# Looking up eight of the last tile's tables on TensorE instead of gathering them

## The chip, the cores and the metric

One core of a Trainium2 chip runs the kernel. The metric is the device time of one execution in microseconds (us), as the median of several runs; lower is better. The core has a matrix engine (TensorE, PE in the profile), a vector engine (VectorE, DVE), a scalar engine (ScalarE, ACT), GpSimd (POOL), which here issues gathers, and SyncE (SP), which here issues the other DMAs.

## The reference

A recommendation model's interaction and top network, for a batch of 2048 rows. 26 embedding tables of 1000 to 125000 rows, each row 128 numbers in float32, are indexed by `ids` (2048 x 26). With the dense input that makes 27 features a row of the batch; all 351 products between pairs of them go, with the dense input, through a network of three layers.

```python
e = stack([tbl_f[ids[:, f]] for f in range(26)], axis=1)          # 2048 x 26 x 128
combined = concatenate([e, r_dense_x[:, None, :]], axis=1)        # 2048 x 27 x 128
interact = einsum('bfd,bgd->bfg', combined, combined)
z = interact[:, triu_i, triu_j]                                   # 2048 x 351, i < j
h = concatenate([z, r_dense_x], axis=1)                           # 2048 x 479
h = maximum(h @ W_top1 + b_top1, 0)                               # 479 x 512
h = maximum(h @ W_top2 + b_top2, 0)                               # 512 x 256
y = h @ W_top3                                                    # 256 x 1
```

## The kernel before

The batch is cut into 16 tiles of 128 rows (`TILES`, numbered 0 to 15; `LAST` is 15). For each tile the kernel collects its 27 feature vectors with the feature dimension on the partitions (`ct`), forms the products between features, writes them to memory and reads them back as the first layer's input.

A feature gets into `ct` in one of two ways. A *gathered* table is fetched by an indirect DMA that GpSimd issues (L426), one for each table and tile, 128 rows each; the 128x128 block is then transposed by TensorE (L493) and copied into `ct` by ScalarE (L611) or VectorE (L753). Transposes go in units of up to eight tables (`t_units`), and each unit waits until all of its gathers have landed. The nine tables of 1000 rows used (`ONE_HOT`, `NO` is 9) can be *looked up* instead (`look_up`): TensorE spreads the ids over the partitions (L437), VectorE compares them with the row numbers of each of eight chunks of 125 rows (`compare`, L731), which gives one-hot matrices, and TensorE multiplies each chunk of the table, split in a high and a low half, by its one-hot matrix (L471 and L472, 16 matmuls in all, accumulated in one bank, in the type float32r). ScalarE copies the result to `looked_up` (`read_table`, L593), already transposed, and later places each tile's half of it in `ct` (`place_table`, L623).

A lookup treats 256 ids, those of two tiles (`BLOCK`). Lookup number q is table q % 9 of tile pair q // 9, where pair 0 is tiles 1 and 2, and pair 6 is tiles 13 and 14: 7 x 9 = 63 lookups (`LOOKUPS`). Tiles 0 and 15 are in no pair and have all 26 tables gathered (`gathered_from` returns 0 for them and 9 for the others); the nine that are otherwise looked up land in the second of the two buffers of `looked_up`, which is free at that time.

The order of work is written out by hand, as one program per engine; each engine runs its program in order, and semaphores hold them together. The products of a tile are done in four units (`products(t, g)`, g from 0 to 3), and behind each stands a gap, which TensorE's program fills in the order: lookups of this gap (`gap_lookups`, which spreads them evenly over the gaps from `lookups_until`), in gap 1 the next tile's first unit of transposes, and pieces of the network (`gap_pieces`). In gap 3 the next tile's other transposes stand ahead of the lookups. The first eight lookups run before tile 0's products, and the last one, number 62, in gap 2 of tile 12. The 51 gaps up to there are the constant `gaps`. Matmul results for transposes and products alternate between two PSUM tensors (`ring`), so a unit waits until the unit before the last has been read. VectorE makes the comparisons of the first lookup of a gap one gap ahead. Up to ten one-hot matrices are kept (`OH_BUFS`).

The network takes two tiles at a time (batches 0 to 6), and tiles 14 and 15 alone (batches 7 and 8), in seven pieces a batch: four for the first layer (L527, L529), two for the second (L535), one for the third (L539). Batch 5's pieces stand in the gaps from tile 12 on. The end of TensorE's program is: products of tile 14, second unit of tile 15's transposes, pieces 0 to 2 of batch 6, third and fourth unit, piece 3 of batch 6, tile 15's four product units, the rest of batch 6, batch 7, batch 8.

GpSimd's program is the list of gathers, tile by tile. `rows` holds three tiles, so a tile's unit waits for the transposes of the tile three before; tile 15's first unit also waits until tile 12's tables have been placed, as it writes into `looked_up`. SyncE stores each tile's products to memory once both readers are done (L343), and loads them back as pairs of a batch (L359, L361).

Of the kernel before, what the change touches and what calls it, by code (L numbers as in the profile page):

```python
# [14 lines left out]
P = 128  # L15
BATCH = 2048
DIM = 128
TABLES = 26
NF = TABLES + 1
TILES = BATCH // P  # L20
LAST = TILES - 1
# [7 lines left out]
NO = len(ONE_HOT)  # L29
NG = len(GATHERED)  # L30
CHUNKS = 8
CROWS = ONE_HOT_ROWS // CHUNKS
OH_BUFS = 10
# [4 lines left out]


BLOCK = 2 * P  # L40
LOOKUPS = (TILES // 2 - 1) * NO
HEAD_LOOKUPS = 8
GAPS = 4

# [36 lines left out]

def gathered_from(t):

    return 0 if t in (0, LAST) else NO


def t_units(t):
# [10 lines left out]
def lookups_until(n):  # L98

    gaps = GAPS * (LAST - 3) + 3  # L100
    return min(LOOKUPS, HEAD_LOOKUPS + -(-n * (LOOKUPS - HEAD_LOOKUPS) // gaps))


def gap_lookups(t, g):
# [85 lines left out]
def dlrm(nc, dense_cols, ids, ids_rows, tables, w1, b1, w2, b2, w3, out):  # L190
    with ExitStack() as ctx:  # L191
# [11 lines left out]
        looked_up = sb("looked_up", [P, 2, NO, BLOCK])  # L203
# [12 lines left out]
        one_hot = sb("one_hot", [CROWS, OH_BUFS, BLOCK], F32R)  # L216
        small = sb("small", [33, BATCH // 2])
        ids16 = small[0:NO, :].bitcast(F16)
# [73 lines left out]
        def gathered_rows(t, f):  # L292


            if f < NO:
                return looked_up[:, 1].rearrange("p k n -> p (k n)")[:, f * DIM:(f + 1) * DIM]
            return rows[:, t % ROW_BUFS, f - NO, :]

        def gram_view(t, gu, b):
# [13 lines left out]
        def ids_bank(q):  # L313


            return ring[1][:, 0, :].rearrange("p (r n) -> p r n", r=2) if q in (2, 3) else spread_ids[:]

        def table_bank(q):

            return (mlp[0] if q < HEAD_LOOKUPS and q % 2 else table_out)[:, 0, :]  # L320

        def acc(b, j):

# [108 lines left out]
        def _(pe):  # L432
            def spread_pair(bank, p):

                for q in range(2 * p, min(2 * p + 2, LOOKUPS)):
                    at = q // NO * BLOCK + P
                    mm = pe.matmul(bank[:, q % 2, :], pick[:, q % NO, :], ids16[:, at:at + BLOCK],  # L437
                                   start=True, stop=True)
                return mm

# [13 lines left out]
            def look_up(q):  # L454

                k = q % NO
                if q < NO:
                    pe.wait_ge(lo_made, q + 1)
                if q > HEAD_LOOKUPS and q % 2:
                    spread((q + 1) // 2)  # L460
                for c in range(CHUNKS):
                    if by_act(q, c):
                        pe.wait_ge(one_hot_made_act, act_made_count(q, c))
                    else:
                        pe.wait_ge(one_hot_made, dve_made_count(q, c))
                    if 3 < q < HEAD_LOOKUPS and q % 2 and c == CHUNKS - 2:
                        spread((q + 1) // 2)
                    if c == 0 and q >= 2:
                        pe.wait_ge(table_read, q - 1 if q < HEAD_LOOKUPS else q)
                    hot = one_hot[:, (q * CHUNKS + c) % OH_BUFS, :]  # L470
                    pe.matmul(table_bank(q), tab_hi[0:CROWS, k, c, :], hot, start=(c == 0), stop=False)  # L471
                    pe.matmul(table_bank(q), tab_lo[0:CROWS, k, c, :], hot, start=False,  # L472
                              stop=(c == CHUNKS - 1)).then_inc(one_hot_used, 1)
                if q == 1:
                    spread(2)
                if q < HEAD_LOOKUPS - 1 and q % 2:
                    spread_act((q + 1) // 2)
# [86 lines left out]
            for t in range(TILES):  # L564
                for g in range(GAPS):
                    products(t, g)
                    if g == 3 and t < LAST - 1:
                        transposes(t + 1, 1)
                        transposes(t + 1, 2)
                    for q in gap_lookups(t, g):  # L570
                        look_up(q)
                    if g == 1 and t < LAST:
                        transposes(t + 1, 0)
                    fill(t, g)
                    if g == 3 and t == LAST - 1:
                        transposes(LAST, 1)
                        for j in range(N1 - 1):
                            mlp_piece(PAIRED - 1, j)
                        transposes(LAST, 2)
                        transposes(LAST, 3)  # L580
                        mlp_piece(PAIRED - 1, N1 - 1)
            for j in range(N1, PIECES):
                mlp_piece(PAIRED - 1, j)
# [5 lines left out]
        def _(act):  # L589
            def read_table(q):  # L590

                act.wait_ge(one_hot_used, CHUNKS * (q + 1))
                act.copy(looked_up[:, q // NO % 2, q % NO, :], table_bank(q)).then_inc(table_read, 1)  # L593

            def compare(q, c):

# [87 lines left out]
            act.wait_ge(weights_loaded, 16 * 6)  # L684
            for t in range(TILES):
                nxt = t + 1
                tables_of = NO if 0 < nxt < LAST else 0
                early = min(tables_of, lookups_until(GAPS * t + 2) - (nxt - 1) // 2 * NO)
                for g in range(GAPS):
                    read_products(t, g)  # L690
                    if g == 3 and act_copies(nxt, 1) and t < LAST - 1:
                        read_transposed(nxt, 1)
                    if g == 3 and t < LAST - 1:
                        read_transposed(nxt, 2)
                    for q in gap_lookups(t, g):
                        read_table(q)
                    if g == 1 and t < LAST:
                        read_transposed(nxt, 0)
                    fill(t, g)
                    if g == 3 and t == LAST - 1:  # L700
                        for j in range(N1 - 1):
                            read_piece(PAIRED - 1, j)
                        read_transposed(nxt, 2)
                        read_piece(PAIRED - 1, N1 - 1)
                    if g == 1 and t < LAST:
                        mm = place_dense(nxt)
                        for k in range(early):
                            mm = place_table(nxt, k)
                        if early == tables_of:
                            mm.then_inc(placed, 1)  # L710
                    if g == 2 and t < LAST and early < tables_of:
                        for k in range(early, NO):
                            mm = place_table(nxt, k)
                        mm.then_inc(placed, 1)
            for j in range(N1, PIECES):
# [6 lines left out]
        def _(dve):  # L722
            def compare(q, c):

                if by_act(q, c):
                    return
                if c == 0:
                    dve.wait_ge(ids_spread, q // 2 + 1)
                if q * CHUNKS + c >= OH_BUFS:
                    dve.wait_ge(one_hot_used, q * CHUNKS + c - OH_BUFS + 1)  # L730
                dve.tensor_scalar(one_hot[:, (q * CHUNKS + c) % OH_BUFS, :], ids_bank(q)[0:CROWS, q % 2, :],  # L731
                                  row_no[0:CROWS, c:c + 1], None, ALU.is_equal).then_inc(one_hot_made, 1)

            def compare_table(q):
# [70 lines left out]
```

## Time and profile before

| | |
|---|---|
| Median of 3 runs | 403.07 us (402.27 to 403.62) |
| Profiled execution | 405.01 us, of which span 403.2 us |
| Mean granted TensorE clock | 0.937 |
| TensorE busy | 345.5 us (86%) |
| VectorE busy | 249.0 us (62%) |
| ScalarE busy | 176.3 us (44%) |
| GpSimd busy | 284.6 us (71%), 299 instructions |
| DMA | mean 89 GB/s, 35.99 MB |
| Chain that ended last | PE 44%, POOL 36%, issue 13% |

The span runs from the first to the last instruction of the profiled execution; a little time lies around it. Busy shares are means over the whole span. The granted clock is given as a share of 2.4 GHz, and it has two levels, 1.2 and 2.4 GHz. The chain that ended last is followed back from the last instruction, at each step to what released it; "issue" in it, and in the idle time of an engine, is time in which the engine waited for nothing that the profile shows.

### The profile page before, as it was taken

How to read it: one execution, taken by the hardware profiler on the slowest of the kernel's cores; microseconds unless marked ns; L12 is line 12 of the kernel's file. 1: busy time of each engine (PE TensorE's matmuls, PEld its weight loads, DVE VectorE, ACT ScalarE, POOL GpSimd, SP SyncE). 2: the span in 40 equal slices, each digit the busy share in tenths (PEclk: the TensorE clock that was granted, in tenths of full speed). 3: DMA queues.
4: the chain of work that ended last, by engine and by line, in shares of the span. 5: the costliest groups of instructions: out<-in, count | busy, mean ns of one | idle time of the engine just before them, and what ended most of it. 6: DMA issues, size and time to landing. Idle time of an engine off the chain costs nothing.

```text
span 403.2 us, 13673 instructions
## 1 busy us (share of the span) xinstructions
PE 345.5 (86%) x5933; PEld 295.3 (73%) x5933; DVE 249.0 (62%) x578; ACT 176.3 (44%) x412; POOL 284.6 (71%) x299
## 2 busy tenths in 40 slices
PE   2777979978899999998999999999999868449697
PEld 1566768867788888887888788788888756337586
DVE  3974698877576878688867887788858410202100
ACT  3894606462726262524434353526262515121333
POOL 8887777777777777777777777777777777777000
PEclk9986689989999999999999999999999987957899
DMA  8994122443322434243424442252425242533020
GB/s 199 249 258 121 46 55 55 93 87 96 78 67 68 96 85 89 69 95 85 89 56 94 103 83 66 67 103 79 89 67 125 62 83 55 123 72 91 14 49 8
DMA packets 62753, 35.99 MB, mean 89 GB/s; under 512 B 51616, under 2 KB 56441, under 8 KB 62685
## 3 DMA queue, kind: packets, MB, share of 16 engines
q0 software_dynamic: 9280, 19.02, 18.8%
q1 hardware_dynamic: 52694, 15.44, 18.4%
q8 instruction: 47, 0.77, 0.8%
q10 hardware_dynamic: 720, 0.66, 0.6%
q14 instruction: 12, 0.10, 0.1%
HBM read 29.33 MB, written 5.76 MB: 87 GB/s over the span
## 4 chain that ended last, share of the span: by engine, by line
PE 44%; POOL 36%; issue 13%; DVE 3%; DMA 2%; POOLq 0%; ACT 0%; DVEq 0%
POOL rows L426 30%; PE table_out L471 9%; PE table_out L472 7%; PE ring L511 7%; PE mlp L527 7%; PE mlp L535 5%; POOL looked_up L426 5%; PE ring L493 4%; DVE one_hot L731 3%; DMA rows<-in_tbl,idx 2%; PE mlp L529 2%; PE spread_ids L437 1%; PE mlp L539 1%; POOLq L191 0%; POOL pick L411 0%
## 5 line engine op out<-in xcount | busy, mean ns | idle before, releaser
L426 POOL DMA_INDIRECT rows<-in_tbl,idx x272 | 260.8, 959 | 82.9 <-issue 82.3
L731 DVE TENSOR_SCALAR one_hot<-spread_ids,row_no 125x256 fp32r<-125x256 f32 x476 | 191.7, 473 | 10.8 <-PE table_out L472 5.7
L471 PE MATMUL table_out<-one_hot,tab_hi 125*128 125x256 f32 x472 | 127.6, 305 | 8.6 <-ACT one_hot L606 3.9
L472 PE MATMUL table_out<-one_hot,tab_lo 125*128 125x256 f32 x472 | 120.8, 290 | 0.0
L471 PEld LDWEIGHTS table_out<-one_hot,tab_hi 125*128 125x128 f32 x472 | 92.5, 196 | 17.9 <-issue 6.3
L472 PEld LDWEIGHTS table_out<-one_hot,tab_lo 125*128 125x128 f32 x472 | 93.0, 197 | 0.1
L749 DVE COPY raw<-ring 123x104 f32<-123x104 f32 x64 | 21.8, 340 | 88.6 <-PE ring L511 86.8
L511 PEld LDWEIGHTS ring<-ct 128*27 128x27 f32 x4096 | 46.8, 106 | 26.5 <-issue 20.4
L611 ACT COPY ct<-ring 128x1024 f32<-128x1024 f32 (+1 forms) x35 | 48.4, 1402 | 37.0 <-PE ring L493 37.0
L511 PE MATMUL ring<-ct 128*27 128x26 f32 x4096 | 56.2, 194 | 6.7 <-issue 3.3
L593 ACT COPY looked_up<-table_out 128x256 f32<-128x256 f32 x59 | 22.5, 381 | 76.5 <-PE table_out L472 76.2
L493 PE MATMUL ring<-ident,rows 128*128 128x128 f32 x272 | 41.0, 295 | 14.5 <-DMA rows<-in_tbl,idx 13.4
L527 PE MATMUL mlp<-pairs,w_sb 117*128 117x256 f32 (+1 forms) x216 | 51.9, 379 | 0.0
L493 PEld LDWEIGHTS ring<-ident,rows 128*128 128x128 f32 x272 | 33.1, 151 | 17.7 <-DMA rows<-in_tbl,idx 16.4
L753 DVE COPY ct<-ring 128x1024 f32<-128x1024 f32 (+1 forms) x15 | 28.2, 1879 | 28.6 <-PE ring L493 28.6
L527 PEld LDWEIGHTS mlp<-pairs,w_sb 117*128 117x128 f32 x216 | 38.7, 204 | 4.7 <-issue 0.7
L616 ACT COPY raw<-ring 123x104 f32<-123x104 f32 x64 | 22.9, 357 | 35.8 <-PE ring L511 33.8
L623 ACT COPY ct<-looked_up 128x128 f32<-128x128 f32 x126 | 33.7, 460 | 0.0
L637 ACT ACTIVATE h<-mlp,b_sb 128x256 f32<-128x256 f32 (+1 forms) x36 | 16.2, 449 | 37.9 <-PE mlp L529 37.9
L535 PE MATMUL mlp<-h,w_sb 128*128 128x256 f32 (+1 forms) x144 | 30.5, 358 | 0.0
L535 PEld LDWEIGHTS mlp<-h,w_sb 128*128 128x128 f32 x144 | 24.2, 190 | 2.3
L426 POOL DMA_INDIRECT looked_up<-in_tbl,idx x18 | 20.9, 1158 | 5.4 <-issue 5.4
(40 smaller groups left out, 181.0 us busy)
## 6 DMA issues: line engine op xcount, KB each, us to landing
z_dram<-raw SPq DMA_DIRECT2D x64, 87.8 KB
rows<-in_tbl,idx POOLq DMA_INDIRECT x272, 2.6
raw<-in_tbl SPq DMA_DIRECT2D x9, 448.0 KB
pairs<-z_dram SPq DMA_DIRECT2D x14, 117.0 KB
pairs<-z_dram SPq DMA_DIRECT2D x7, 104.0 KB
w_sb<-in_W_top SPq DMA_DIRECT2D x1, 702.0 KB
dense_t<-in_dense_cols ACTq DMA_DIRECT2D x5, 128.0 KB, 2.4
w_sb<-in_W_top SPq DMA_DIRECT2D x1, 512.0 KB
```

The lines of the kernel that those rows point to most:

```text
L426: pool.indirect_dma_start(gathered_rows(t, f), None, tables[table], bass.IndirectOffsetOnAxis(ap=idx[:, t, table:table + 1], axis=0)).then ...
L471: pe.matmul(table_bank(q), tab_hi[0:CROWS, k, c, :], hot, start=(c == 0), stop=False)
L472: pe.matmul(table_bank(q), tab_lo[0:CROWS, k, c, :], hot, start=False, stop=(c == CHUNKS - 1)).then_inc(one_hot_used, 1)
L493: mm = pe.transpose(ring[n % 2][:, i // 4, (i % 4) * P:(i % 4 + 1) * P], gathered_rows(t, first + i), ident[:])
L511: mm = pe.matmul(ring[n % 2][row:row + PER_TILE * NF, i // 4, cols], some.rearrange("p s f -> p (s f)"), some[:, :, 0:ZCOLS], start=True, ...
L527: pe.matmul(acc(b, j), w1_sb[0:PCHUNK, c, m], pairs[:, b % 2, c, 0:cols], start=(c == 0), stop=False)
L535: mm = pe.matmul(acc(b, j), w2_sb[:, c, m], h1[:, c, 0:cols], start=(c == 0), stop=(c == N1 - 1))
L611: act.copy(*transposed_unit(t, u)).then_inc(ring_read_act, 1)
L616: act.copy(z_view(t, gu, 0), gram_view(t, gu, 0)).then_inc(ring_read_act, 1)
L623: return act.copy(ct_features(t, k, 1)[:, 0], looked_up[:, b % 2, k, at:at + P].rearrange("p (s g) -> p s g", s=SBLK))
L731: dve.tensor_scalar(one_hot[:, (q * CHUNKS + c) % OH_BUFS, :], ids_bank(q)[0:CROWS, q % 2, :], row_no[0:CROWS, c:c + 1], None, ALU.is_equa ...
L753: dve.tensor_copy(*transposed_unit(t, u)).then_inc(ring_read_dve, 1)
```

## The change

Tile 15 is treated like the paired tiles for its first eight one-hot tables. `gathered_from(15)` becomes 8, so 18 tables are gathered, in units of 8, 8 and 2, and the ninth one-hot table stays the first of them. The lookups become 71: numbers 63 to 70 are tables 0 to 7 of tile 15, and each handles the 128 ids of that tile (`lookup_cols`), so the spreading, the comparisons, the 16 matmuls and the copy all have 128 columns where the others have 256. `lookups_until` leaves the first 63 where they were and gives one new lookup to each of the next eight gaps: gap 3 of tile 12, the four of tile 13, and gaps 0 to 2 of tile 14. The first seven of tile 15's placements follow its dense column in ScalarE's program for gap 1 of tile 14, and the eighth follows in gap 2. The fourth unit of transposes is no longer there.

```diff
-LOOKUPS = (TILES // 2 - 1) * NO
+LAST_GATHERED = 1
+LOOKUPS = TILES // 2 * NO - LAST_GATHERED
+PAIR_LOOKUPS = (TILES // 2 - 1) * NO
...
 def gathered_from(t):
 
-    return 0 if t in (0, LAST) else NO
+    return 0 if t == 0 else NO - LAST_GATHERED if t == LAST else NO
...
 def lookups_until(n):
 
     gaps = GAPS * (LAST - 3) + 3
-    return min(LOOKUPS, HEAD_LOOKUPS + -(-n * (LOOKUPS - HEAD_LOOKUPS) // gaps))
+    if n > gaps:
+        return min(LOOKUPS, PAIR_LOOKUPS + n - gaps)
+    return HEAD_LOOKUPS + -(-n * (PAIR_LOOKUPS - HEAD_LOOKUPS) // gaps)
+
+
+def lookup_cols(q):
+
+    return BLOCK if q < PAIR_LOOKUPS else P
...
             if f < NO:
-                return looked_up[:, 1].rearrange("p k n -> p (k n)")[:, f * DIM:(f + 1) * DIM]
+                return looked_up[:, 1, f, 0:DIM]
...
-            return (mlp[0] if q < HEAD_LOOKUPS and q % 2 else table_out)[:, 0, :]
+            return (mlp[0] if q < HEAD_LOOKUPS and q % 2 else table_out)[:, 0, 0:lookup_cols(q)]
...
-                    mm = pe.matmul(bank[:, q % 2, :], pick[:, q % NO, :], ids16[:, at:at + BLOCK],
+                    cols = lookup_cols(q)
+                    mm = pe.matmul(bank[:, q % 2, 0:cols], pick[:, q % NO, :], ids16[:, at:at + cols],
                                    start=True, stop=True)
...
-                    hot = one_hot[:, (q * CHUNKS + c) % OH_BUFS, :]
+                    hot = one_hot[:, (q * CHUNKS + c) % OH_BUFS, 0:lookup_cols(q)]
...
                         transposes(LAST, 2)
-                        transposes(LAST, 3)
                         mlp_piece(PAIRED - 1, N1 - 1)
...
-                act.copy(looked_up[:, q // NO % 2, q % NO, :], table_bank(q)).then_inc(table_read, 1)
+                act.copy(looked_up[:, q // NO % 2, q % NO, 0:lookup_cols(q)], table_bank(q)).then_inc(table_read, 1)
...
-                tables_of = NO if 0 < nxt < LAST else 0
+                tables_of = gathered_from(min(nxt, LAST))
...
-                        for k in range(early, NO):
+                        for k in range(early, tables_of):
...
-                dve.tensor_scalar(one_hot[:, (q * CHUNKS + c) % OH_BUFS, :], ids_bank(q)[0:CROWS, q % 2, :],
+                cols = lookup_cols(q)
+                dve.tensor_scalar(one_hot[:, (q * CHUNKS + c) % OH_BUFS, 0:cols], ids_bank(q)[0:CROWS, q % 2, 0:cols],
                                   row_no[0:CROWS, c:c + 1], None, ALU.is_equal).then_inc(one_hot_made, 1)
```

## Rows read from the trace of the kernel before

**Rows 1.** Page, costliest groups: line, engine, operation, tiles, forms, count | busy, mean ns | idle.
```profile
L426 POOL DMA_INDIRECT rows<-in_tbl,idx x272 | 260.8, 959 | 82.9 <-issue 82.3
L731 DVE TENSOR_SCALAR one_hot<-spread_ids,row_no 125x256 fp32r<-125x256 f32 x476 | 191.7, 473 | 10.8 <-PE table_out L472 5.7
...
L472 PE MATMUL table_out<-one_hot,tab_lo 125*128 125x256 f32 x472 | 120.8, 290 | 0.0
...
L593 ACT COPY looked_up<-table_out 128x256 f32<-128x256 f32 x59 | 22.5, 381 | 76.5 <-PE table_out L472 76.2
...
L527 PE MATMUL mlp<-pairs,w_sb 117*128 117x256 f32 (+1 forms) x216 | 51.9, 379 | 0.0
```

**Rows 2.** Timeline of GpSimd: start us, us, engine line op out<-in count [idle before].
```profile
303.81 0.94 POOL L426 DMA_INDIRECT rows<-in_tbl,idx  x1 [0.30 <-issue]
...
359.98 0.95 POOL L426 DMA_INDIRECT rows<-in_tbl,idx  x1 [0.30 <-issue]
...
362.48 0.95 POOL L426 DMA_INDIRECT rows<-in_tbl,idx  x1 [0.30 <-issue]
...
372.48 0.95 POOL L426 DMA_INDIRECT rows<-in_tbl,idx  x1 [0.30 <-issue]
```

**Rows 3.** Chain that ended last, in order of time: start us, us, what.
```profile
372.48 2.51 DMA rows<-in_tbl,idx
...
380.92 2.19 issue
```

**Rows 4.** Timeline of TensorE, lookups and ordinary work while it is never short of work.
```profile
315.05 0.39 PE L471 MATMUL table_out<-one_hot,tab_hi 125*128 125x256 f32 x1
...
317.06 1.46 PE L527 MATMUL mlp<-pairs,w_sb 117*128 117x256 f32 x6
...
322.87 1.46 PE L527 MATMUL mlp<-pairs,w_sb 117*128 117x256 f32 x6
...
324.69 0.84 PE L511 MATMUL ring<-ct 128*27 128x26 f32 x64
```

**Rows 5.** Timeline of TensorE, waits for gathers and the work behind them.
```profile
331.39 1.97 PE L493 MATMUL ring<-ident,rows 128*128 128x128 f32 x8 [3.06 <-DMA rows<-in_tbl,idx]
...
353.55 1.97 PE L493 MATMUL ring<-ident,looked_up 128*128 128x128 f32 x8 [5.97 <-DMA looked_up<-in_tbl,idx]
...
362.67 0.48 PE L493 MATMUL ring<-ident,looked_up 128*128 128x128 f32 x1 [4.07 <-DMA rows<-in_tbl,idx]
...
364.43 2.77 PE L527 MATMUL mlp<-pairs,w_sb 117*128 117x256 f32 x6
...
372.56 1.10 PE L493 MATMUL ring<-ident,rows 128*128 128x128 f32 x8 [0.97 <-DMA rows<-in_tbl,idx]
...
375.51 2.77 PE L527 MATMUL mlp<-pairs,w_sb 117*128 117x256 f32 x6
...
378.72 2.20 PE L511 MATMUL ring<-ct 128*27 128x26 f32 x211
```

**Rows 6.** Windows: us, busy us (count) of PE, PEld, DVE, ACT, POOL, clock, DMA.
```profile
341.20:362.70 21.50, 9.63 (x286) 7.52 (x286) 3.36 (x5) 4.68 (x9) 16.27 (x18) 0.73 0.43 94
```

**Rows 7.** Timeline of TensorE, the last two batches of 128 columns.
```profile
389.41 0.83 PE L527 MATMUL mlp<-pairs,w_sb 117*128 117x128 f32 x6
...
390.31 0.83 PE L527 MATMUL mlp<-pairs,w_sb 117*128 117x128 f32 x6
...
394.86 0.94 PE L527 MATMUL mlp<-pairs,w_sb 117*128 117x128 f32 x6
```

**Rows 8.** Timeline of VectorE, one lookup's eight comparisons.
```profile
303.56 3.19 DVE L731 TENSOR_SCALAR one_hot<-spread_ids,row_no 125x256 fp32r<-125x256 f32 x8
```

**Rows 9.** Timeline of ScalarE, table placements and one transposed unit.
```profile
316.62 2.12 ACT L623 COPY ct<-looked_up 128x128 f32<-128x128 f32 x8
...
355.56 2.03 ACT L611 COPY ct<-ring 128x1024 f32<-128x1024 f32 x1 [7.04 <-PE ring L493]
```

**Rows 10.** Timeline of SyncE's queue, the last load of pairs.
```profile
392.44 0.47 SPq L361 DMA_DIRECT2D pairs<-z_dram  x1
```

## The prediction, made before the change was built or timed

> **What bounds the kernel now.** I read the groups of the page first, for who is never idle. GpSimd issues 272 gathers into `rows` (18 more go into `looked_up`), and the idle time before them is all "issue", the 0.30 us that follows every gather: it practically never waits for anyone [rows 1]. Its pace late in the kernel is (372.48 - 359.98) / 10 = 1.25 us a gather, back to back until the last one starts at 372.48 [rows 2]. Then the chain of waits, for what comes after: it goes from that gather's landing (372.48 + 2.51 = 374.99) into TensorE and stays on TensorE's work until the end, with one hole of 2.19 us called issue [rows 3]. So GpSimd bounds the kernel up to tile 15's gathers, and TensorE alone afterwards.
>
> Then the timeline of TensorE, for where it is short of work. Until tile 13's last gather it isn't: lookup, piece and products stand end to end [rows 4]. Once the lookups stop (the last begins at 315.05) it waits for gathers: 3.06 us before 331.39, 5.97 before 353.55, 4.07 before 362.67, 0.97 before 372.56 [rows 5]. From 341.2 to 362.7 it is busy 9.63 of 21.5 us, at a mean granted clock of 0.73 [rows 6]. This idle time is where the change puts work.
>
> **The gathers that go.** Eight gathers at 1.25 us are 10.0 us of GpSimd's list. They are not 10 us of the kernel, and the positions tell why. Before, tile 15 has 26 gathers, in units of 8, 8, 8 and 2; the first starts at 372.48 - 25 x 1.25 = 341.2. After, it has 18, in units of 8, 8 and 2, starting at the same moment, as everything ahead of them is untouched. The first two units are still eight gathers each: gather 16, which completes the second, stays at 341.2 + 15 x 1.25 = 359.98, and TensorE's transposes of it at 362.67 [rows 2, 5]. What comes forward is the rest: the last gather starts at 362.48 instead of 372.48 [rows 2] and lands by 365.1 (with the 2.51 of [rows 3]).
>
> **What TensorE does then.** Before: second unit at 362.67; three pieces of the MLP, 364.43 to 372.56 - 0.97 = 371.59; third unit from 372.56; fourth; the fourth piece from 375.51; products of tile 15 from 378.72 [rows 5]. After: second unit and three pieces the same, to 371.59. The unit of two tables landed 6.5 us earlier and starts at once: 0.3 us (a tenth of a us per transpose, [rows 5]: eight in 1.10), to 371.9. Then the fourth piece. Before, it took 378.72 - 375.51 = 3.2 us, at the lower of the clock's two levels, 1.2 GHz, after two waits; behind 7 us of unbroken work it takes what the same shape takes at 2.4 GHz, 324.69 - 322.87 = 1.82 [rows 4, 5]. Products of tile 15 start at 371.9 + 1.85 = 373.75: 378.72 - 373.75 = **4.97 us earlier**. ScalarE's copy of the two tables' transposes falls into the fourth piece, and VectorE's of the second unit ends before 367.
>
> **The tail.** Behind 378.72 stand products, the rest of batch 6, then the batches of tiles 14 and 15: 403.2 - 378.72 = 24.5 us. Tile 15's own detour through memory runs beside it: the last pairs load is issued by 392.44 + 0.47 = 392.9 [rows 10] and the batch that needs it starts at 394.86 without a wait being shown [rows 7]. Both start from tile 15's products and shift together, so I leave the 24.5 us. I also leave the hole of 2.19 us [rows 3]: it stands inside the densest run of instructions (256 small matmuls), which stays. If it went, 2.2 us more would be won; if one more like it came, as much lost.
>
> **The eight lookups.** They are instructions 63 to 70, one in each gap from tile 12's fourth to tile 14's third, each 16 matmuls of 128 columns, with eight comparisons, a copy and a placement. A lookup of 256 columns takes 317.06 - 315.05 = 2.0 us, so 0.12 us a matmul [rows 4]. At 128 columns no row shows this type. Bounds for a matmul: below, half of 0.12, 0.06 us; above, the full fp32 product of the same width. That one is split in two instructions (216 for 9 batches x 4 pieces x 3 chunks = 108 products, where the 472 of one table half are one for each of 59 x 8 chunks [rows 1]), and eight instructions of 128 columns take 390.31 - 389.41 = 0.90 us, 0.112 each, 0.225 for a product [rows 7]. I take 0.112, the nearest row for one instruction with a weight load of 128 columns and 128 columns moved: a lookup is 16 x 0.112 + 0.1 = 1.9 us, plus 0.2 for spreading ids at every second one. Sum 8 x 1.9 + 4 x 0.2 = 16.0 us (bounds 8.5 and 30).
>
> Does the idle time cover them? TensorE's other work from 323.0 (tile 13's last unit transposed) to tile 15's products, at 2.4 GHz: seven pieces like that of 322.87 and two of the second layer of the same length, 9 x 1.88 = 16.9; the small last piece 0.6; eight product units at up to 0.84 [rows 4], 6.6; four units of eight transposes at 0.9, 3.6; two small units 0.4: 28.1, say 28.6 with hand-overs. So the products can't start before 323.0 + 28.6 + 16.0 = 367.6, and the gathers allow 373.75: covered, with 6 us over. Walked gap by gap, with 2.0 us a lookup: tile 14's first transposes begin near 334.5 instead of 331.39, the waits at 331.39 and 341.3 vanish, tile 15's first unit begins near 354.6 instead of 353.55, tile 14's last products end near 359.1, and TensorE then waits 3.6 us for 362.67, where it waited 4.07. In the rows waits of 3.06 and more are each followed by eight transposes in about 1.97 us instead of 1.10 [rows 5], the lower clock, so I leave the first unit and piece after 362.67 at their old length.
>
> VectorE: a group of eight comparisons of 256 columns is 3.19 us [rows 8], so at most 8 x 3.2 = 25 us and at least half, into an engine that is busy 3.36 of 21.5 us [rows 6]. Each group is issued one gap ahead of its lookup, and gaps are 3.8 us and more; what queues behind it are the short product copies, so hidden. ScalarE: eight copies at under 0.38 [rows 1] and eight placements at 0.26 (2.12 for eight, [rows 9]) make 5.1 us beside 4.68 busy of 21.5 [rows 6]. Seven placements stand between the copy of tile 15's first unit and the read of tile 14's third product unit, which delays that read, and so SyncE's store of tile 14, by about 2 us; TensorE needs that bank only at 362.67, and the pairs only 20 us later. GpSimd's one wait on placements is for tile 12's, long done. If this cover were gone, each us past it would be one of the kernel.
>
> A rule weighed: among the rows, a gather at 303.81 inside a group of comparisons (303.56 to 306.75) lasts 0.94, as the ones beside an idle VectorE do [rows 2, 8]. The Trainium skill, "SBUF — State Buffer", in its account of the port that VectorE and GpSimd share, says that `tensor_scalar` is among the operations that can take that pair exclusively and block GpSimd. By the row the gathers keep 1.25 us and the sum stands; by the rule they would lengthen, and it is the fourth rival.
>
> **Sum.** 403.2 - 4.97 = 398.2 us of span. The profiled execution took 405.01, 1.8 around its span, against a median of 403.07; I take the saving off the median: **398.1 us**.
>
> **Rivals.**
> 1. *The narrow matmul runs at a quarter rate* (the other side). If fp32r keeps its rate only at the width that the kernel uses, 256, and 128 columns cost what full fp32 does, 0.225 us a matmul, a lookup is 16 x 0.225 + 0.1 = 3.7 and the eight with spreads 30.4. TensorE is then never short of work after 323.0, and tile 15's products start at 323.0 + 28.6 + 30.4 = 382.0, 3.3 us later than now: 406.4. It decides from (378.72 - 323.0 - 28.6 - 0.8) / 8 = 3.3 us a lookup on. For it: every fp32 row here costs four times the fp32r rate, and no row is fp32r at 128. Against it: type, not width, picks the rate in all rows.
> 2. *TensorE stays at 2.4 GHz to the end of the batch.* If the wait before 362.67 doesn't cost the clock, the second unit takes 0.9 and three pieces 5.6, to 369.2, and the products start at 371.3: 7.4 us earlier, 395.7. For it: 16 us more work between 323 and 359. Against it: the wait is still 3.6 us.
> 3. *Nothing measurable*: the hole of 2.19 us doubles and landings slip behind tile 14's later store, 402.5 to 403.5.
> 4. *Comparisons hold gathers up.* With one gather a group stretched by about its own length of 0.94 us, gather 16 comes 8 us late, the products at 381.8: 406.1. The row at 303.81 speaks against it.
> 5. *All 10 us come off*: 393.1. It needs the second unit earlier, and nothing moves its gathers.
>
> **Numbers.** Forecast 0.50 (its own range 396.9 to 399.4), rival 1 0.24, rival 2 0.15, rival 3 0.07, rival 4 0.02, rival 5 0.02. The range of 394.8 to 407.0 takes in the forecast, rivals 2 and 3 and most of 1. A change under 0.3% can't be told from none: faster 0.67, same 0.07, slower 0.26.
>
> **What would show it.** Right: GpSimd's last gather starts near 362.5; transposes of tile 15's second unit near 362.7, its last unit directly behind the third piece; tile 15's products near 373.7; lookups of about 1.9 us. Wrong: matmuls of 0.2 us or two instructions per table half in the new lookups (rival 1), no wait left on gathers after 325, gathers longer than 0.95 beside comparisons, or a wait for pairs before the last batch.

## The result, and the profile after

The changed kernel took 396.94 us (median of 4 runs, 394.39 to 399.87) against 403.35 us (4 runs, 402.27 to 406.52) of the kernel before: a ratio of 0.9852, with a 95% interval of 0.9809 to 0.9894. Run once more for the experiments it took 399.66 us (6 runs, 395.65 to 401.79), a ratio of 0.9896 (0.9846 to 0.9946) to the kernel before on that chip (402.74). A ratio is that of the means of the fast runs, without the slow ones (here 406.52 of the kernel before and 401.79 of the repetition), so it isn't the quotient of the medians. So it is 1.0 to 1.5% faster, 4 to 6 us. Its own runs lie 5 us apart, which matters for everything below. The profiled execution took 397.06 us, 395.2 of it span, at a mean granted clock of 0.957 (before: 403.2 and 0.937).

GpSimd's timeline of the changed kernel shows tile 15's first gather, its gather 16 and its last:

```profile
341.60 0.94 POOL L435 DMA_INDIRECT looked_up<-in_tbl,idx  x1 [0.30 <-issue]
...
360.32 0.95 POOL L435 DMA_INDIRECT rows<-in_tbl,idx  x1 [0.30 <-issue]
...
362.82 0.94 POOL L435 DMA_INDIRECT rows<-in_tbl,idx  x1 [0.30 <-issue]
```

They answer to [rows 2]: gather 16 has hardly moved (359.98 before), the last one starts 9.7 us earlier (372.48 before).

TensorE's timeline of the changed kernel, from the last wait to the second layer of batch 6, answers to [rows 5]:

```profile
362.85 1.09 PE L503 MATMUL ring<-ident,rows 128*128 128x128 f32 x8 [1.44 <-DMA rows<-in_tbl,idx]
363.78 1.46 PE L537 MATMUL mlp<-pairs,w_sb 117*128 117x256 f32 x6
...
367.24 1.46 PE L537 MATMUL mlp<-pairs,w_sb 117*128 117x256 f32 x6
...
368.97 0.38 PE L503 MATMUL ring<-ident,rows 128*128 128x128 f32 x2
369.19 1.46 PE L537 MATMUL mlp<-pairs,w_sb 117*128 117x256 f32 x6
...
371.01 2.61 PE L521 MATMUL ring<-ct 128*27 128x26 f32 x207
375.13 0.60 PE L521 MATMUL ring<-ct 128*27 128x26 f32 x49 [1.50 <-issue]
375.66 3.72 PE L545 MATMUL mlp<-h,w_sb 128*128 128x256 f32 x16
```

The second unit starts where it did (362.67 before). The two tables' unit runs at 368.97, directly behind the third piece and without a wait, and the products of tile 15 start at 371.01 instead of 378.72, 7.7 us earlier. From there to the end it is 24.2 us, 24.5 before, hole included: 1.50 us of "issue" after 207 matmuls, where it was 2.19 after 211.

The same stretch as in [rows 6], busy time by engine and the clock, in the changed kernel:

```profile
341.20:362.70 21.50, 20.07 (x439) 17.43 (x438) 12.08 (x39) 10.30 (x34) 16.14 (x18) 1.00 0.37 89
```

The columns are those of [rows 6]. TensorE is busy 20.07 of 21.5 us where it was 9.63, VectorE 12.08 where it was 3.36, and the mean clock is 1.00 where it was 0.73. The idle time took the lookups, and the clock stayed up in it. That isn't so in every profile (last section).

The lookups themselves, in TensorE's timeline of the changed kernel, two matmuls of one at the low clock and two of the next:

```profile
324.02 0.41 PE L482 MATMUL table_out<-one_hot,tab_lo 125*128 125x128 f32 x1
324.24 0.41 PE L481 MATMUL table_out<-one_hot,tab_hi 125*128 125x128 f32 x1
...
331.14 0.28 PE L481 MATMUL table_out<-one_hot,tab_hi 125*128 125x128 f32 x1
331.25 0.28 PE L482 MATMUL table_out<-one_hot,tab_lo 125*128 125x128 f32 x1
```

One instruction for each half of a chunk, and a spacing of 0.11 us at 2.4 GHz: rival 1, the quarter rate, is out. The first lookup ran at 1.2 GHz, 0.21 us apart.

### The profile page after: what moved, and what is told of

It is laid out like the page before. It is cut to its first block, busy times and chain, and to the rows that moved or that the text cites. A ratio compares the mean times of both kernels' runs of the same rounds, so it can differ in the third digit from the quotient of the medians.

```text
span 395.2 us, 14015 instructions
## 1 busy us (share of the span) xinstructions
PE 355.0 (90%) x6061; PEld 306.9 (78%) x6061; DVE 264.3 (67%) x641; ACT 178.2 (45%) x428; POOL 277.3 (70%) x291
## 4 chain that ended last, share of the span: by engine, by line
PE 43%; POOL 38%; issue 13%; ACT 2%; DVE 2%; DMA 1%; POOLq 0%; ACTq 0%; DVEq 0%
POOL rows L435 34%; PE table_out L481 8%; PE mlp L537 7%; PE table_out L482 7%; PE ring L521 6%; PE mlp L545 5%; PE ring L503 4%; POOL looked_up L435 3%; PE mlp L539 2%; DVE one_hot L741 2%; PE spread_ids L447 1%; DMA rows<-in_tbl,idx 1%; PE mlp L549 1%; ACT ct L632 1%; ACT ct L620 1%
## 5 line engine op out<-in xcount | busy, mean ns | idle before, releaser
L741 DVE TENSOR_SCALAR one_hot<-spread_ids,row_no 125x256 fp32r<-125x256 f32 (+1 forms) x540 | 209.1, 458 | 12.9 <-PE table_out L482 7.9
L481 PE MATMUL table_out<-one_hot,tab_hi 125*128 125x256 f32 (+1 forms) x536 | 145.0, 305 | 8.3 <-ACT one_hot L615 3.4
L482 PE MATMUL table_out<-one_hot,tab_lo 125*128 125x256 f32 (+1 forms) x536 | 137.6, 291 | 0.0
L481 PEld LDWEIGHTS table_out<-one_hot,tab_hi 125*128 125x128 f32 x536 | 106.9, 199 | 18.1 <-issue 6.5
L482 PEld LDWEIGHTS table_out<-one_hot,tab_lo 125*128 125x128 f32 x536 | 107.2, 200 | 0.1
L602 ACT COPY looked_up<-table_out 128x256 f32<-128x256 f32 (+1 forms) x67 | 24.8, 370 | 87.3 <-PE table_out L482 87.3
L620 ACT COPY ct<-ring 128x1024 f32<-128x1024 f32 (+2 forms) x35 | 47.0, 1362 | 25.2 <-PE ring L503 25.2
L537 PE MATMUL mlp<-pairs,w_sb 117*128 117x256 f32 (+1 forms) x216 | 49.2, 364 | 0.0
L632 ACT COPY ct<-looked_up 128x128 f32<-128x128 f32 x134 | 36.1, 470 | 0.0
L447 PE MATMUL spread_ids<-small,pick 9*128 9x256 f16 (+1 forms) x69 | 13.4, 274 | 10.8 <-DVE one_hot L741 5.1
```

The lines of the kernel that those rows point to most:

```text
L537: pe.matmul(acc(b, j), w1_sb[0:PCHUNK, c, m], pairs[:, b % 2, c, 0:cols], start=(c == 0), stop=False)
L602: act.copy(looked_up[:, q // NO % 2, q % NO, 0:lookup_cols(q)], table_bank(q)).then_inc(table_read, 1)
L620: act.copy(*transposed_unit(t, u)).then_inc(ring_read_act, 1)
L632: return act.copy(ct_features(t, k, 1)[:, 0], looked_up[:, b % 2, k, at:at + P].rearrange("p (s g) -> p s g", s=SBLK))
L741: dve.tensor_scalar(one_hot[:, (q * CHUNKS + c) % OH_BUFS, 0:cols], ids_bank(q)[0:CROWS, q % 2, 0:cols], row_no[0:CROWS, c:c + 1], None, A ...
```

## The experiments

Three questions: what each half of the change is worth, what sets the price of a narrow lookup, and what can still be had.

**The two halves apart.** Theory A said that the shorter list of gathers and the higher clock each give a part; rival B that the lookups only cost; rival C that the clock is all. First the changed kernel once more. It ran on the same chip as the next two kernels, the four with a piece between the products, and `pieces_first_again`; the runs with 256 and 64 columns, with five tables alone, and `pieces_first` are from a second chip. The kernel before took 402.74 and 403.38 us on the one, 402.79 on the other.

> The changed kernel as it is, for comparison on one chip with the others. Both theories: as measured before, a ratio near 0.985 to the kernel before, about 397 us, tile 15's products start near 371, all work from 341 on at the full clock.

Measured: 399.66 us, ratio 0.9896; products of tile 15 from 371.17. In the profiled execution the second layer of batch 6, behind a hole of 1.77 us, took 5.2 us instead of 3.7, at a mean granted clock of 0.70, which the first profile didn't have.

No gathers and no lookups:

```diff
-LOOKUPS = TILES // 2 * NO - LAST_GATHERED
+LOOKUPS = (TILES // 2 - 1) * NO
...
-                act.wait_ge(table_read, b * NO + k + 1)
+                act.wait_ge(table_read, min(LOOKUPS, b * NO + k + 1))
...
-                early = min(tables_of, lookups_until(GAPS * t + 2) - (nxt - 1) // 2 * NO)
+                early = 7 if nxt == LAST else min(tables_of, lookups_until(GAPS * t + 2) - (nxt - 1) // 2 * NO)
```

> The eight gathers are gone and the eight lookups are not done either: tile 15's first eight tables are placed from whatever the buffer holds, so that part of the output is left out. Theory A (two gains add up: the shorter list of gathers takes about 5.0 us off, and the lookups' own work keeps TensorE at 2.4 GHz, which gives about 2.4 us more): without the lookups the low clock stays in the stretches before tile 15's first and second unit, so tile 15's products start near 373.7 and the time is about 398.4, some 1.5 to 2.5 us above the changed kernel although 128 matmuls fewer are done. Rival B (the lookups only cost, the whole gain comes from the gathers): this one is as fast as the changed kernel or faster, 395 to 397.

Measured: 399.07 us, ratio 0.9900 (0.9866 to 0.9933), the same as with the lookups. TensorE's timeline of this kernel:

```profile
361.34 1.97 PE L503 MATMUL ring<-ident,rows 128*128 128x128 f32 x8 [5.33 <-DMA rows<-in_tbl,idx]
363.10 2.17 PE L537 MATMUL mlp<-pairs,w_sb 117*128 117x256 f32 x6
...
365.54 1.46 PE L537 MATMUL mlp<-pairs,w_sb 117*128 117x256 f32 x6
...
369.00 0.38 PE L503 MATMUL ring<-ident,rows 128*128 128x128 f32 x2
...
371.04 2.26 PE L521 MATMUL ring<-ct 128*27 128x26 f32 x219
375.41 0.51 PE L521 MATMUL ring<-ct 128*27 128x26 f32 x37 [2.12 <-issue]
```

The unit behind the wait does run at the low clock (1.97 us for eight transposes), as theory A said, but the next piece starts at 365.54, 2.44 us after the first, where that took 3.42 before: the clock came back sooner. That the products start at 371.04, as in the changed kernel and not at theory A's 373.7, has a second reason: GpSimd's whole list was earlier in this profile, gather 16 at 358.67 instead of 360.32 (the last section has the cause). Counted from the start of the second unit the products come 9.70 us later, against 8.16 and 8.13 in the two profiles of the changed kernel. So these profiles do show 1.5 us for the clock, as theory A had it; but the pair with the break, further down, shows the opposite (9.42 us with the lookups, 8.12 without). The runs show no difference, and their intervals, 1.4 us to either side here and 2.0 for the changed kernel, could hide one of 1.5. So rival B holds in that the lookups don't cost; whether they give anything through the clock isn't shown.

Lookups done, gathers kept:

```diff
-    return 0 if t == 0 else NO - LAST_GATHERED if t == LAST else NO
+    return 0 if t in (0, LAST) else NO
...
                         transposes(LAST, 2)
+                        transposes(LAST, 3)
...
+                if q >= PAIR_LOOKUPS:
+                    act.copy(distance[:, 0:P], table_bank(q)[0:CROWS]).then_inc(table_read, 1)
+                    return
...
-                tables_of = gathered_from(min(nxt, LAST))
+                tables_of = NO if 0 < nxt < LAST else 0
```

> All 26 tables of tile 15 are gathered as before, and the eight lookups are done in the same gaps all the same, their results thrown away. Theory A: the waits for gathers 24 and 26 of tile 15 stay (transposes at about 372.6 and 375.0), the clock is up when they come, so only the lower clock in the last piece before tile 15's products can be saved: products start at 377.3 to 378.7, time 401.7 to 403. Rival C (the gain is the clock alone, and the gathers don't matter): about 397 to 399.

Measured: 404.58 us, ratio 1.0045 (1.0017 to 1.0072): slower than before by about 1.8 us, and outside theory A's 401.7 to 403. TensorE's timeline:

```profile
362.33 0.48 PE L503 MATMUL ring<-ident,looked_up 128*128 128x128 f32 x1 [4.99 <-DMA rows<-in_tbl,idx]
...
371.81 1.10 PE L503 MATMUL ring<-ident,rows 128*128 128x128 f32 x8 [0.22 <-DMA rows<-in_tbl,idx]
374.33 0.44 PE L503 MATMUL ring<-ident,rows 128*128 128x128 f32 x2 [1.42 <-DMA rows<-in_tbl,idx]
...
376.43 2.12 PE L521 MATMUL ring<-ct 128*27 128x26 f32 x199
380.62 0.67 PE L521 MATMUL ring<-ct 128*27 128x26 f32 x57 [2.08 <-issue]
381.22 5.41 PE L545 MATMUL mlp<-h,w_sb 128*128 128x256 f32 x16
```

The waits for gathers 24 and 26 stay, as theory A had it, and the products start at 376.43, 0.9 us ahead of its range. Its sum has the hole of before (2.19 us, here 2.08), but not the second layer at 5.41 us instead of 3.72, at a mean granted clock of 0.68. From the products on that makes 1.6 us more than before, while 2.3 us were gained ahead of them, so this one profile doesn't explain why the runs are slower than before by 1.8 us. What the runs do show is that the lookups without the shorter list gain nothing: the gathers carry the gain, and rival C is out. And the clock that the extra work keeps up in one place can be missing in the next.

**The price of a narrow lookup.** Wider by two, with the ids of tiles 14 and 15, and narrower by two:

```diff
 def lookup_cols(q):
 
-    return BLOCK if q < PAIR_LOOKUPS else P
+    return BLOCK
...
-                    at = q // NO * BLOCK + P
+                    at = q // NO * BLOCK + P if q < PAIR_LOOKUPS else BATCH - BLOCK
...
-                at = (t - 1) % 2 * P
+                at = (t - 1) % 2 * P if t < LAST else P
```

> The eight new lookups take 256 columns each, those of tiles 14 and 15, of which tile 15's half is used. If a matmul of 128 columns is held by its weight load, at 0.112 us, then twice the columns cost 0.120, 1.0 us for all eight lookups on TensorE, and the time is that of the changed kernel within 0.5 to 1 us; VectorE's groups grow from 2.1 to 3.2 us and stay hidden. If the columns set the pace, each lookup doubles, 14 us more, and TensorE runs out of idle time: 403 or more.

```diff
-    return BLOCK if q < PAIR_LOOKUPS else P
+    return BLOCK if q < PAIR_LOOKUPS else P // 2
```

> The eight new lookups take 64 columns, half of tile 15's ids; the other half is placed from what the buffer holds, so that part of the output is left out. Weight load as the limit: the spacing of the matmuls stays at 0.11 us at the full clock. Columns as the limit: it falls to about 0.06.

Measured: 397.16 us for 256 columns (ratio 0.9837, 0.9769 to 0.9904), one run of 396.63 for 64. TensorE's timeline with 256 columns, then with 64:

```profile
336.03 0.28 PE L481 MATMUL table_out<-one_hot,tab_hi 125*128 125x256 f32 x1
336.15 0.28 PE L482 MATMUL table_out<-one_hot,tab_lo 125*128 125x256 f32 x1
```

```profile
336.41 0.28 PE L481 MATMUL table_out<-one_hot,tab_hi 125*128 125x64 f32 x1
336.52 0.28 PE L482 MATMUL table_out<-one_hot,tab_lo 125*128 125x64 f32 x1
```

0.12 us at 256 columns, 0.11 at 64, 0.11 at 128: below 256 the columns don't set the pace. That the load of 128 weight columns does is what is left, and was not tried by itself. By the spacing, TensorE gains 1 us over all eight lookups by their being narrow, which the times are too few to show; VectorE's groups drop from 3.2 to 2.1 us, in time that it had.

**How many gathers have to go.** Theory A: only as many as let the last unit land by the end of the third piece. Rival D: each is worth its share.

```diff
-LAST_GATHERED = 1
+LAST_GATHERED = 4
```

> Five lookups instead of eight, 21 gathers for tile 15 in units of 8, 8 and 5. The last gather then starts 3 x 1.25 = 3.7 us later, near 366.2, and lands near 368.8; the third piece ends near 369.0. Theory A (gather 16 and the pieces behind it set the end, so that only so many gathers need to go as let the last unit land by the third piece's end): the same time as the changed kernel within 1 us, about 398 to 400. Rival D (each gather taken off the list is worth its share of the gain): 5/8 of the gain only, some 1.5 to 2.2 us slower than the changed kernel.

Measured: 402.82 us, ratio 0.9985 (0.9952 to 1.0017), 3.2 us above the changed kernel (that one measured on the other chip) and outside both expectations. TensorE's timeline:

```profile
360.46 1.97 PE L503 MATMUL ring<-ident,rows 128*128 128x128 f32 x8 [3.86 <-DMA rows<-in_tbl,idx]
...
369.26 0.71 PE L503 MATMUL ring<-ident,rows 128*128 128x128 f32 x5
...
371.63 1.46 PE L521 MATMUL ring<-ct 128*27 128x26 f32 x129
375.02 1.31 PE L521 MATMUL ring<-ct 128*27 128x26 f32 x127 [1.93 <-issue]
378.43 5.87 PE L545 MATMUL mlp<-h,w_sb 128*128 128x256 f32 x16 [2.10 <-issue]
```

What theory A said of the gathers holds: five transposes at 369.26 without a wait. The products start at 371.63 (371.01 and 371.17 with eight tables), but gather 16 started 2.6 us earlier here (357.77) than in the first profile of the changed kernel. From the second unit on it is 11.17 us instead of 8.16: 0.3 for three transposes more, the rest for the low clock behind a wait of 3.86 us. The profile with eight tables of 256 columns has nearly the same (a wait of 2.87, then 10.89 us), so this part isn't the five tables'. The other loss is behind the products' start, in two holes of 1.93 and 2.10 us and 5.87 us for the second layer, together 6.2 us more than no hole and the full clock would give (1.93 + 2.10 + 5.87 - 3.72); the changed kernel's two profiles have 1.5 and 3.3 us of this. Why five tables bring a second hole isn't shown.

**The holes.** They stand in the products of tile 15, 256 small matmuls in a row: after 207 of them in four profiles of the changed kernel or of its variants with another number of columns, 211 before, 219 without lookups, 199 and 129 in the others. The first try puts a piece between the second and third unit, and the two tables' unit one piece earlier:

```diff
                     products(t, g)
+                    if t == LAST and g == 1:
+                        mlp_piece(PAIRED - 1, N1 - 1)
...
-                        for j in range(N1 - 1):
+                        for j in range(N1 - 2):
                             mlp_piece(PAIRED - 1, j)
                         transposes(LAST, 2)
-                        mlp_piece(PAIRED - 1, N1 - 1)
+                        mlp_piece(PAIRED - 1, N1 - 2)
```

ScalarE's program has the same order. The next three, with their theory E, have the same break, the kernel before without the earlier unit: there only the piece moves.

> The changed kernel with the fourth piece of batch 6 put between tile 15's second and third unit of products, and the two tables' transposes one piece earlier. If the hole of 1.5 us in tile 15's products comes from 256 small matmuls in a row using up the instructions fetched ahead, the break gives the fetch 1.8 us to catch up and the hole goes: 1 to 1.5 us less than the changed kernel, about 395.7. If it is tied to something else (a fixed place in the instruction stream), the hole stays and the time is the same within 0.5 us.

Measured: 395.70 us (6 runs, 394.63 to 398.3), ratio 0.9832 (0.9793 to 0.9872). TensorE's timeline:

```profile
360.31 1.97 PE L503 MATMUL ring<-ident,rows 128*128 128x128 f32 x8 [3.99 <-DMA rows<-in_tbl,idx]
...
369.73 1.30 PE L521 MATMUL ring<-ct 128*27 128x26 f32 x128
...
372.88 1.49 PE L521 MATMUL ring<-ct 128*27 128x26 f32 x128
374.31 3.72 PE L545 MATMUL mlp<-h,w_sb 128*128 128x256 f32 x16
```

No hole in the products and no low clock behind them; ahead of them there is one, behind a wait of 3.99 us. The time is 4 us under the changed kernel's of that chip, but 1.2 under its first measurement, and the two intervals still touch (0.9872 and 0.9846).

> The kernel before (26 gathers, no lookups for tile 15), with one edit: the fourth piece of batch 6 stands between tile 15's second and third unit of products. Theory E (the issue holes of about 2 us in tile 15's products, seen in every profile in which the 256 small matmuls stand in a row, are instructions that run out, and a piece in between lets them catch up): products start near 376.2, after the last unit's copy, the hole goes, 1.9 us of the low clock in the piece may go too; 398.5 to 400.5. If the hole belongs to the changed program's position only, it stays: 401.5 to 403.

> Five lookups with the piece between the products. The unit of five tables now stands behind the second piece, where it may wait up to 1.5 us for its last gather. Theory E (five lookups cost 3 us over the changed kernel only by the second hole and the low clock behind it): with the break both holes go, 396.5 to 398.5, against 395.7 for eight lookups with the break. Rival D (each gather is worth its share): 5/8 of the gain is lost whatever stands there, 400 or more.

> The piece between the products, eight gathers fewer and no lookups either (tile 15's first eight tables are placed from what the buffer holds, that part of the output is left out). What the lookups themselves cost is the difference to 395.7. If they lie wholly in time in which TensorE waited for gathers: 395.2 to 396.2. If they cost through delays of transposes or of ScalarE: 394.5 or less. If they pay through the clock: 396.5 or more.

Measured: 402.83 us (ratio 1.0003, 0.9976 to 1.0029), 399.26 (0.9889, 0.9853 to 0.9925) and 396.47 (0.9850, 0.9815 to 0.9885). The kernel before with the break has no hole in its profile, as theory E has it, and still gains nothing in the runs, where E expected 398.5 to 400.5. Its profile pays elsewhere: TensorE waits 0.91 us for VectorE's copy before the products, and the six large matmuls between them take 2.93 us instead of 1.46, at the low clock. TensorE's timeline of five tables with the break shows why it can't be the whole story:

```profile
373.66 1.32 PE L521 MATMUL ring<-ct 128*27 128x26 f32 x128
377.63 3.61 PE L545 MATMUL mlp<-h,w_sb 128*128 128x256 f32 x16 [2.65 <-issue]
```

The hole has moved behind the products and is 2.65 us long; 399.26 - 2.65 would lie in theory E's range, and rival D's 400 or more wasn't reached: neither is borne out. Without lookups the profile has 0.63 us of it, in the last unit. So a break moves the hole and sometimes removes it. What it waits for stays open: "issue" says only that nothing recorded released it, and that instructions run out is my reading, not shown. The third kernel, 0.3 us above its range, gives one answer all the same: 396.47 without the lookups and 395.70 with them, with intervals that overlap, so the eight lookups cost nothing that can be measured, as in the pair without the break.

**What is still to be had.** TensorE waits for gather 16 (1.4 us in the changed kernel's profile, 4.0 in that with the break), while pieces of batch 6 could run. So with the break, and besides:

```diff
-                        transposes(LAST, 1)
                         for j in range(N1 - 2):
                             mlp_piece(PAIRED - 1, j)
-                        transposes(LAST, 2)
+                        transposes(LAST, 1)
                         mlp_piece(PAIRED - 1, N1 - 2)
+                        transposes(LAST, 2)
```

> The kernel with the fourth piece between tile 15's products, and now the first two pieces of batch 6 put ahead of tile 15's second unit of transposes, the third behind that unit, then the two tables' unit. If TensorE's wait for gather 16 is what the changed kernel now pays (1.0 to 4.0 us shown in its profiles before that unit), the two pieces fill it: two pieces from 356 to 360, the unit at 362.7 or as soon as landed, the products of tile 15 from about 366.5 instead of 369.7, some 3 us off: 392.5 to 393.5. If the pieces can't start by then, since the pairs of batch 6 or ScalarE's placements are late, or TensorE has no idle time left, the gain is under 1 us: 395 or more.

> The reordered kernel once more, beside the others on one chip: 0.973 of the kernel before, 392 to 393.

Measured: 392.36 us (6 runs, 390.42 to 394.04), ratio 0.9727 (0.9679 to 0.9775), and on the first chip 391.55 us (390.47 to 392.22), ratio 0.9712 (0.9683 to 0.9741). It beats both kernels, the one before by 10 to 12 us. TensorE's timeline:

```profile
357.82 1.56 PE L537 MATMUL mlp<-pairs,w_sb 117*128 117x256 f32 x6
...
359.65 1.46 PE L537 MATMUL mlp<-pairs,w_sb 117*128 117x256 f32 x6
...
362.35 1.09 PE L503 MATMUL ring<-ident,rows 128*128 128x128 f32 x8 [0.81 <-DMA rows<-in_tbl,idx]
...
365.01 0.38 PE L503 MATMUL ring<-ident,rows 128*128 128x128 f32 x2
366.30 1.57 PE L521 MATMUL ring<-ct 128*27 128x26 f32 x128 [0.90 <-ACT ct L622]
...
370.99 3.72 PE L545 MATMUL mlp<-h,w_sb 128*128 128x256 f32 x16
```

Two pieces stand ahead of the unit at 362.35, 0.81 us of the wait is left, and the products start at 366.30, as expected. Both profiles show no hole. The same order in the kernel before was not run, so how much of this gain needs the change isn't shown.

## Why the prediction was right, and where it was off

The forecast was 398.1 us, 4.97 less than before. By the means behind the ratios the change is worth 6.0 us (397.04 against 402.99) and, the second time, 4.3 (398.82 against 403.09), so the forecast lies between. In the profiles it is 8.0 us (395.2 against 403.2 of span), 3.0 more than worked out, and that the times come nearer is partly chance: the execution profiled before had been 1.9 us slower than its median. Step by step:

- *Gathers that go.* Gather 16 unmoved, the last one 9.7 us earlier, second unit at 362.85: as worked out. That only what stands behind the third piece is saved, not 10 us, held.
- *What TensorE does then.* The unit of two tables without a wait, 0.2 us; the fourth piece 371.01 - 369.19 = 1.82 us, forecast 1.85. But the products started at 371.01 and not 373.75. This step was mis-sized: the second unit and three pieces took 368.97 - 362.85 = 6.1 us, where I left the 8.9 of before, because the clock was up. I had made that rival 2, at 0.15, with products at 371.3. The same stretch took 6.1 us in the second profile and in that with 64 columns, but 8.9, as forecast, in that with 256: both cases occur. The expected wait of 3.6 us before that unit was 1.44: I had walked the gaps at 2.4 GHz throughout, while the profile shows a wait of 2.69 us before 321.78 and the low clock from about 323 until about 330, so TensorE came later.
- *Rival 2 and the cause of the gain.* Rival 2 named what the profile shows, but the gain in time isn't the clock's: without any lookups the time is the same, and with the lookups alone nothing is gained. In the profile without lookups the low clock behind gather 16 cost 1.5 us, where I had left in 2.8 (8.9 against 6.1). How long the low clock lasts differs between executions, and a price taken from one profile carries that.
- *The tail.* 24.2 us for 24.5, hole included. But the second profile has 26.0 there, with 5.2 us for the second layer; I had no term for a low clock behind the hole.
- *The eight lookups.* 0.112 us a matmul was right at the full clock, by the row that was nearest (128 weight columns, 128 columns moved), and the runs at 64 and 256 columns bear out why that was the nearest. Rival 1 is out. They were hidden, as worked out; the first one cost double.
- *VectorE, ScalarE, SyncE.* A group of comparisons took 2.1 us, within its bounds. The store of tile 14 was issued at 363.05 instead of 359.27, 3.8 us later where I had said 2, and nothing waited for it.
- *Rivals 3, 4, 5.* The time fell clear of rival 3's 402.5, and no hole doubled in the changed kernel. Gathers beside comparisons kept 0.94 us, so rival 4 is out. Rival 5 is out with gather 16.

## What to carry to other kernels

When work is taken off the list of the engine that bounds a kernel, find the item on that list that the next engine waits for first: only what stands behind that item can be saved, and the gain is read from the waiting engine, not from the list. When two profiles are compared, count from the event that starts the stretch: here the list alone shifts everything behind it by up to 2.6 us from one execution to the next. Then ask what the waiting engine could do in the meantime: moving two pieces ahead of the wait, and one into the products, brought 5 to 7 us on top of the change's own 4 to 6. Work put into idle time cost nothing measurable here (eight lookups, with and without: 395.70 and 396.47), and its narrowness bought almost nothing, since the spacing was the same from 64 to 128 columns.

## What the runs showed of the hardware

GpSimd practically never waits for anyone, and yet its list reached tile 15 at 341.6 in the changed kernel's profile, at 341.2 before, and at 339.2 in that with 64 columns. The difference arises before 45 us. GpSimd's timeline of the kernel before, then VectorE's:

```profile
9.53 2.00 POOL L426 DMA_INDIRECT looked_up<-in_tbl,idx  x1 [0.31 <-issue]
11.84 0.94 POOL L426 DMA_INDIRECT looked_up<-in_tbl,idx  x1 [0.30 <-issue]
13.09 1.94 POOL L426 DMA_INDIRECT looked_up<-in_tbl,idx  x1 [0.31 <-issue]
```

```profile
9.51 1.21 DVE L742 TENSOR_TENSOR tab_lo<-raw,tab_hi 125x1024 fp32r<-125x1024 f32 x1
...
12.99 1.21 DVE L742 TENSOR_TENSOR tab_lo<-raw,tab_hi 125x1024 fp32r<-125x1024 f32 x1
```

A subtraction `tab_lo = raw - tab_hi` (L742, two operands in SBUF) stands beside each gather of 1.9 to 2.0 us. In the profiles of before and after, all nine subtractions have a gather longer than 0.94 us next to them, and outside the first 50 us no gather is longer than 0.97, comparisons or not. Before, the nine add 7.7 us to the list; with 64 columns, where eight are hit and some only a little, 5.7: that is the 2 us between 341.2 and 339.2. It comes out so in all 14 profiles: tile 15's first gather starts anywhere from 339.0 to 341.6, and less what the subtractions added (5.3 to 8.1 us) it is 333.5 to 333.8. The Trainium skill, "SBUF — State Buffer", section "Who interferes with whom", says that `tensor_tensor` with both inputs in SBUF contends with GpSimd's reads, and that an operation with at most one input there, outside the two-port modes, doesn't. The rows agree with both halves: the comparisons read PSUM, and the gathers beside them stay at 0.94 to 0.97 us. So my fourth rival read the rule too widely, and had the right mechanism at the wrong instruction. On a list that bounds the kernel this is 5 to 8 us; that another engine or place for the subtractions would save them was not tried.

The second thing is the low clock behind a hole of about 2 us in dense work: 16 matmuls of the second layer took 5.2, 5.4 and 5.9 us in three profiles, at a mean granted clock of 0.70, 0.68 and 0.61, and 3.7 in the others with such a hole.

The third is that the low clock moves. TensorE's windows of the changed kernel, then of that with 256 columns (columns as in [rows 6]):

```profile
300.00:340.00 40.00, 36.99 (x592) 31.53 (x582) 23.58 (x65) 13.58 (x33) 30.25 (x33) 0.91 0.36 82
340.00:372.00 32.00, 30.42 (x641) 26.52 (x641) 14.12 (x40) 14.23 (x42) 17.98 (x20) 1.00 0.36 79
```

```profile
300.00:340.00 40.00, 39.67 (x748) 34.13 (x740) 31.19 (x74) 18.02 (x48) 30.25 (x33) 1.00 0.34 82
340.00:372.00 32.00, 28.78 (x460) 24.40 (x449) 14.96 (x31) 10.62 (x28) 16.53 (x18) 0.89 0.35 80
```

In the first, a wait of 2.69 us before 321.78 was followed by the low clock; TensorE came late to gather 16, waited only 1.44 us for it, and kept the full clock. In the second there was neither, so it came early, waited 2.87 us, and paid the low clock behind that wait. The second profile of the changed kernel and that with 64 columns are of the first kind (0.87 and 0.83, then 1.00), that with the break (`piece_between`) is of the second (1.00, then 0.89). When the low clock strikes stays open; with the subtractions above it is what the profiles offer for runs of one kernel that lie 5 us apart.
